# The first tiles of a transformer layer's projections: loads spaced out, two tiles on shared weight pieces, statistics moved one step ahead

### What is the reference?

```
x = x + attn(layernorm(x));  x = x + ffn(layernorm(x))       # x: (4, 2048, 2048) float32
# attn:
q    = rmsnorm(x @ w_dq, g_q) @ w_uq            # 768 -> 16 heads of 128 + 64
kv   = rmsnorm(x @ w_dkv, g_kv)                 # 512
k_nope, v = kv @ w_uk, kv @ w_uv
k_pe = apply_rope(x @ w_kr, cos, sin)           # 64, shared by the heads
cos, sin = cos/sin(outer(t, 1 / 10000 ** (arange(0, 64, 2) / 64)))
scores = (q_nope . k_nope + q_pe . k_pe) * 192 ** -0.5, causal, softmax
out  = (attn @ v) @ w_o
# ffn: w_down @ (silu(w_gate @ x) * (w_up @ x)), W = (wq - 128) * scale
```

### Which lines change?

The load of tile 1 and those of the key-value weights are issued once tile 0 has arrived, that of tile 2 once the second weight piece is there, that of tile 3 after the fourth. TensorE transposes tiles 0 and 1 first and projects both from each quarter of the weights in turn. VectorE's `stats` is divided: `moments` (mean and variance) runs three tiles ahead, `shift` (reciprocal and shift) two tiles ahead; ScalarE's `deviation` goes with the moments, and `normalise` stands first in a step of the loop over tiles 2 to 7. The angles are computed behind the statistics of tiles 0 and 1, in one wide product in place of 16 narrow ones, and with fused operations in place of pairs.

```diff
@@ sync_program
     rows(0)
     e.dma_start(out=m.pos[:, :], in_=d.pos).then_inc(*s.pos_in.dma("positions"))
+    e.wait_ge(*s.x_in[0].at(0))
     rows(1)
     e.dma_start(out=m.gkv[:, :], in_=d.g_kv_b).then_inc(*s.gkv_in.dma("g kv"))
     for n in range(2, NT):
-        if 4 <= n < 8:
+        if n < 4:
+            e.wait_ge(*s.wkvr_in[2 * n - 3].at("kvr"))
+        elif n < 8:
             e.wait_ge(*s.act.at("h", n - 4))
@@ tensor_program
-    def project_kv(n):
-
-        t.wait_ge(*s.dve.at("hT", n))
-        t.wait_ge(*s.act.at("hT", n))
-        if n >= 2:
-            t.wait_ge(*s.dve.at("kv", n - 2 if n < 9 else n - 1))
-        for c in range(16):
-            if n == 0 and c % 4 == 0:
-                t.wait_ge(*s.wkvr_in[c // 4].at("kvr"))
+    def project_kv(n, c0=0, c1=16):
+
+        if c0 == 0:
+            t.wait_ge(*s.dve.at("hT", n))
+            t.wait_ge(*s.act.at("hT", n))
+            if n >= 2:
+                t.wait_ge(*s.dve.at("kv", n - 2 if n < 9 else n - 1))
+        if n == 0:
+            t.wait_ge(*s.wkvr_in[c0 // 4].at("kvr"))
+        for c in range(c0, c1):
             i = t.matmul(kv_bank(m, n)[:, :], m.hT[n % 2][:, c, :], m.wkvr[:, c, 0:KVL], start=(c == 0), stop=(c == 15))
-        i.then_inc(*pe.up("kv", n))
+        if c1 == 16:
+            i.then_inc(*pe.up("kv", n))
...
     turn(0)
-    for n in range(8):
+    turn(1)
+    for c in range(0, 16, 4):
+        project_kv(0, c, c + 4)
+        project_kv(1, c, c + 4)
+    project_rest(0)
+    turn(2)
+    project_rest(1)
+    turn_kv(0)
+    for n in range(2, 8):
         turn(n + 1)
         project_kv(n)
         project_rest(n)
-        if n:
-            turn_kv(n - 1)
+        turn_kv(n - 1)
@@ vector_program
-    for n in range(NT):
-        v.tensor_scalar(m.ta[:, n, :], m.invf[:, :], m.pos[:, n:n + 1], None, ALU.mult).then_inc(*dve.up("angle"))
+        v.tensor_tensor(m.ta[:, :, :], m.invf[:, :].unsqueeze(1).to_broadcast([128, NT, 32]),
+                        m.pos[:, :].unsqueeze(2).to_broadcast([128, NT, 32]), ALU.mult).then_inc(*dve.up("angle"))
...
-        v.tensor_scalar(m.t1[:, :, :], m.tk[:, :, :], part, None, ALU.mult).then_inc(*dve.up("part"))
-        after()
-        v.tensor_sub(m.ta[:, :, :], m.ta[:, :, :], m.t1[:, :, :]).then_inc(*dve.up("reduced"))
+            v.scalar_tensor_tensor(m.ta[:, :, :], m.tk[:, :, :], -part, m.ta[:, :, :], ALU.mult, ALU.add).then_inc(*dve.up("reduced"))
...
-    stats(0)
+    moments(0)
+    shift(0)
+    moments(1)
+    shift(1)
+    angles()
     turned_left(0)
-    stats(1)
+    turned_left(1)
+    sine_squared()
+    moments(2)
+    shift(2)
+    sine_tables()
+    moments(3)
...
+    kv_rows(0)
+    rotate_key(0)
+    shift(3)
+    turned_left(2)
+    moments(4)
+    kv_rows(1)
+    rotate_key(1)
-    for n in range(8):
+    for n in range(2, 8):
+        shift(n + 2)
         turned_left(n + 1)
-        stats(n + 2)
+        if n < 7:
+            moments(n + 3)
         kv_rows(n)
         rotate_key(n)
...
+            moments(10)
     for n in range(8, NT):
...
-            stats(n + 2)
+            shift(n + 2)
...
         cq_rows(n)
+        if n + 3 < NT:
+            moments(n + 3)
@@ scalar_program
     deviation(0)
     normalise(0)
-    turned_right(0)
     deviation(1)
     normalise(1)
+    turned_right(0)
+    turned_right(1)
+    trig()
...
-    for n in range(8):
+    deviation(2)
+    normalise(2)
+    deviation(3)
+    kv_root(0)
+    kv_root(1)
+    normalise(3)
+    turned_right(2)
+    deviation(4)
+    kv_columns(copy, a, m, s, act, 0)
+    for n in range(2, 8):
+        normalise(n + 2)
         turned_right(n + 1)
-        deviation(n + 2)
-        normalise(n + 2)
+        if n < 7:
+            deviation(n + 3)
         kv_root(n)
-        if n:
-            kv_columns(copy, a, m, s, act, n - 1)
+        kv_columns(copy, a, m, s, act, n - 1)
```

More of the change, by code:

```diff
@@ L769, in vector_program @@
     v.tensor_scalar(m.iden[:, :], m.idif[:, :], 0.0, None, ALU.is_equal).then_inc(*dve.up("identity"))
-    v.wait_ge(*s.act.at("freq"))
-    v.wait_ge(*s.pos_in.at("positions"))
-    for n in range(NT):
-        v.tensor_scalar(m.ta[:, n, :], m.invf[:, :], m.pos[:, n:n + 1], None, ALU.mult).then_inc(*dve.up("angle"))
-    after()
-    v.tensor_scalar(m.tk[:, :, :], m.ta[:, :, :], INV2PI, None, ALU.mult).then_inc(*dve.up("turns"))
-    after()
-    v.tensor_scalar(m.tk[:, :, :], m.tk[:, :, :], MAGIC, None, ALU.add).then_inc(*dve.up("turns up"))
@@ L779, in vector_program, with angles @@
-    after()
-    v.tensor_scalar(m.tk[:, :, :], m.tk[:, :, :], -MAGIC, None, ALU.add).then_inc(*dve.up("turns whole"))
-    for part in (C_HI, C_MID, C_LO):
+    def angles():
+        v.wait_ge(*s.act.at("freq"))
+        v.wait_ge(*s.pos_in.at("positions"))
+        v.tensor_tensor(m.ta[:, :, :], m.invf[:, :].unsqueeze(1).to_broadcast([128, NT, 32]),
+                        m.pos[:, :].unsqueeze(2).to_broadcast([128, NT, 32]), ALU.mult).then_inc(*dve.up("angle"))
         after()
-        v.tensor_scalar(m.t1[:, :, :], m.tk[:, :, :], part, None, ALU.mult).then_inc(*dve.up("part"))
+        v.tensor_scalar(m.tk[:, :, :], m.ta[:, :, :], INV2PI, None, ALU.mult).then_inc(*dve.up("turns"))
@@ L784, in vector_program @@
         after()
-        v.tensor_sub(m.ta[:, :, :], m.ta[:, :, :], m.t1[:, :, :]).then_inc(*dve.up("reduced"))
-    v.wait_ge(*s.act.at("sine"))
-    v.tensor_mul(m.t1[:, :, :], m.tk[:, :, :], m.tk[:, :, :]).then_inc(*dve.up("sine squared"))
-    def stats(n):
+        v.tensor_scalar(m.tk[:, :, :], m.tk[:, :, :], MAGIC, None, ALU.add).then_inc(*dve.up("turns up"))
+        after()
+        v.tensor_scalar(m.tk[:, :, :], m.tk[:, :, :], -MAGIC, None, ALU.add).then_inc(*dve.up("turns whole"))
+        for part in (C_HI, C_MID, C_LO):
+            after()
+            v.scalar_tensor_tensor(m.ta[:, :, :], m.tk[:, :, :], -part, m.ta[:, :, :], ALU.mult, ALU.add).then_inc(*dve.up("reduced"))
@@ new lines, in sine_squared, with sine_tables @@
+    def sine_squared():
+        v.wait_ge(*s.act.at("sine"))
+        v.tensor_mul(m.t1[:, :, :], m.tk[:, :, :], m.tk[:, :, :]).then_inc(*dve.up("sine squared"))
+    def sine_tables():
+        v.wait_ge(*s.act.at("trig"))
+        v.scalar_tensor_tensor(m.tk[:, :, :], m.tk[:, :, :], 2.0, m.t2[:, :, :], ALU.mult, ALU.mult).then_inc(*dve.up("sine 2"))
+        v.tensor_scalar(m.ta[:, :, :], m.t1[:, :, :], -2.0, 1.0, ALU.mult, ALU.add).then_inc(*dve.up("cosine 2"))
+        after()
+        v.scalar_tensor_tensor(m.sin[:, :, :], m.tk[:, :, :], 2.0, m.ta[:, :, :], ALU.mult, ALU.mult).then_inc(*dve.up("sin"))
+        v.tensor_mul(m.t1[:, :, :], m.tk[:, :, :], m.tk[:, :, :]).then_inc(*dve.up("sine 2 squared"))
+        after()
+        v.tensor_scalar(m.cos[:, :, :], m.t1[:, :, :], -2.0, 1.0, ALU.mult, ALU.add).then_inc(*dve.up("cos"))
@@ L791, in stats, with moments @@
+    def moments(n):
         st = m.st[n % 3]
@@ L798, in stats, with shift @@
         v.bn_aggr(st[:, 24:26], st[:, 0:24]).then_inc(*dve.up("var", n))
+    def shift(n):
+        st = m.st[n % 3]
         v.wait_ge(*s.act.at("dev", n))
@@ L848, in value_rows @@
         v.tensor_copy(m.v[:, hg * 4:(hg + 1) * 4, kc, 0:VD], m.ps_v[0][:, :].rearrange("p (h f) -> p h f", h=4)).then_inc(*dve.up("v", n))
-    stats(0)
-    turned_left(0)
-    stats(1)
-    v.wait_ge(*s.gkv_in.at("g kv"))
[L854 to L865, removed]
-    for n in range(8):
+    moments(0)
[3 more added lines that the diff above has]
+    angles()
+    turned_left(0)
+    turned_left(1)
[4 more added lines that the diff above has]
+    moments(3)
+    v.wait_ge(*s.gkv_in.at("g kv"))
+    v.tensor_scalar(m.mask[0:64, :], m.mdif[0:64, :], 0.0, None, ALU.is_ge).then_inc(*dve.up("mask own"))
+    kv_rows(0)
[7 more added lines that the diff above has]
+        shift(n + 2)
         turned_left(n + 1)
-        stats(n + 2)
+        if n < 7:
+            moments(n + 3)
         kv_rows(n)
         rotate_key(n)
-        if n == 0:
-            v.tensor_scalar(m.mask[0:64, :], m.mdif[0:64, :], 0.0, None, ALU.is_ge).then_inc(*dve.up("mask own"))
         if n == 7:
@@ L1033, in scalar_program @@
     a.activation(m.invf[:, :], m.invfr[:, :], AF.Exp, scale=-LOG1E4_32).then_inc(*act.up("freq"))
-    a.wait_ge(*s.dve.at("reduced"))
-    a.activation(m.tk[:, :, :], m.ta[:, :, :], AF.Sin, scale=0.25).then_inc(*act.up("sine"))
     def deviation(n):
@@ L1080, in value_rows, with trig @@
         a.activation(m.v[:, hg * 4:(hg + 1) * 4, kc, 0:VD], m.ps_v[1][:, :].rearrange("p (h f) -> p h f", h=4), AF.Copy).then_inc(*act.up("v", n))
+    def trig():
+        a.wait_ge(*s.dve.at("reduced"))
+        a.activation(m.tk[:, :, :], m.ta[:, :, :], AF.Sin, scale=0.25).then_inc(*act.up("sine"))
     deviation(0)
     normalise(0)
-    turned_right(0)
     deviation(1)
     normalise(1)
+    turned_right(0)
+    turned_right(1)
+    trig()
     a.wait_ge(*s.dve.at("sine squared"))
```

(10 more changed lines are left out.)

### What does the profiler show before the change?

One profiled execution on the slowest core, in us unless ns is written; L12 is line 12 of the kernel. 1 busy time (PEld: TensorE's weight loads), 2 busy tenths in 40 slices (PEclk: granted clock), 3 DMA queues, 4 the chain that ended last, 5 costly groups with the idle time before them and its releaser, 6 DMA issues.

```text
span 1728.3 us, 26048 instructions; the slowest of 8 cores (1723.0 to 1728.3 us)
## 1 busy us (share of the span) xinstructions
PE 1601.4 (93%) x8937; PEld 801.8 (46%) x9108; DVE 630.3 (36%) x1141; ACT 451.0 (26%) x760; POOL 168.9 (10%) x513
## 2 busy tenths in 40 slices
PE   1679999988988888999999999999999999999996
PEld 1345544455555555444444444444444444444442
DVE  5545536544444443544222222222222221423322
ACT  2544425666666665222010000000100000000000
POOL 0000003222222332000000000000000000201101
PEclk9889999999999999999999999999999999999998
DMA  8741024102121114437444333344443335847542
GB/s 217 171 122 50 25 37 74 26 3 45 30 38 26 26 26 135 184 135 249 161 160 160 146 146 146 146 156 162 164 152 146 146 146 177 261 150 240 186 131 73
DMA packets 34990, 215.04 MB, mean 124 GB/s; under 512 B 5296, under 2 KB 5296, under 8 KB 13232
## 3 DMA queue, kind: packets, MB, share of 16 engines
q1 hardware_dynamic: 23840, 164.33, 26.0%
q0 software_dynamic: 11024, 49.03, 12.7%
HBM read 219.34 MB, written 16.78 MB: 137 GB/s over the span
## 4 chain that ended last, share of the span: by engine, by line
PE 86%; DVE 5%; issue 4%; ACT 2%; DMA 1%; POOL 0%; DVEq 0%; ACTq 0%; SPq 0%; POOLq 0%
PE ps_up__57 L1293 9%; PE ps_gate__56 L1293 9%; PE ps_gate__58 L1293 9%; PE ps_up__59 L1293 9%; PE ps_f__48 L664 3%; PE ps_v__28 L544 2%; PE ps_cq__30 L508 2%; PE ps_kv__27 L494 2%; PE ps_x__42 L748 2%; PE ps_y__61 L1347 1%; PE ps_y__63 L1347 1%; PE ps_y__65 L1347 1%; PE ps_y__67 L1347 1%; PE ps_y__66 L1347 1%; PE ps_y__62 L1347 1%
## 5 line engine op out<-in xcount | busy, mean ns | idle before, releaser
L1366 DVE TENSOR_SCALAR ring<-stg 128x2048 bf16<-128x2048 int32 x132 | 156.8, 1221 | 165.7 <-PE ps_y__67 L1347 131.6
L1293 PE MATMUL ps_gate__56<-h2T,ring 128*128 128x512 bf16 x688 | 154.5, 379 | 2.5 <-ACT h2T L1428 1.3
L1293 PE MATMUL ps_up__57<-h2T,ring 128*128 128x512 bf16 x691 | 154.9, 379 | 0.7
L1293 PE MATMUL ps_up__59<-h2T,ring 128*128 128x512 bf16 x690 | 154.6, 379 | 0.7
L1293 PE MATMUL ps_gate__58<-h2T,ring 128*128 128x512 bf16 x690 | 154.6, 379 | 0.7
L1398 DVE SCALAR_TENSOR_TENSOR act<-ps_up__59,sup_c__7,gate 128x1024 bf16<-128x1024 f32 x22 | 28.3, 1284 | 226.1 <-PE ps_up__59 L1293 226.1
L1398 DVE SCALAR_TENSOR_TENSOR act<-ps_up__57,sup_c__7,gate 128x1024 bf16<-128x1024 f32 x22 | 28.2, 1284 | 221.0 <-PE ps_up__57 L1293 221.0
L1293 PEld LDWEIGHTS ps_gate__56<-h2T,ring 128*128 128x128 bf16 x704 | 68.7, 98 | 84.4 <-issue 1.7
L1293 PEld LDWEIGHTS ps_up__57<-h2T,ring 128*128 128x128 bf16 x704 | 68.8, 98 | 83.1
L1293 PEld LDWEIGHTS ps_gate__58<-h2T,ring 128*128 128x128 bf16 x704 | 68.8, 98 | 83.2
L1293 PEld LDWEIGHTS ps_up__59<-h2T,ring 128*128 128x128 bf16 x704 | 68.7, 98 | 83.2
(11 more groups left out here) (317 smaller groups left out, 2583.3 us busy)
## 6 DMA issues: line engine op xcount, KB each, us to landing
stg<-wg SPq DMA_DIRECT2D x44, 1024.0 KB, 7.0
stg<-wu SPq DMA_DIRECT2D x44, 1024.0 KB, 4.8
stg<-wd SPq DMA_DIRECT2D x44, 1024.0 KB, 4.9
x<-x_oth SPq DMA_DIRECT2D x8, 1024.0 KB, 13.8
x<-x_own SPq DMA_DIRECT2D x8, 1024.0 KB, 4.8
x1t<-x_own SPq DMA_DIRECT2D x8, 1024.0 KB, 5.4
x_scr<-x1t POOLq DMA_DIRECT2D x8, 1024.0 KB, 4.5
x1r<-x_scr POOLq DMA_DIRECT2D x32, 256.0 KB, 6.4
```

The lines of the kernel that those rows point to most:

```text
L1293: i = t.matmul(pp[:, nt * 512:(nt + 1) * 512], m.ring[g % RING][:, c * 128:(c + 1) * 128], m.h2T[:, c:c + 1, nt * 512:(nt + 1) * 512], sta ...
L1366: v.tensor_scalar(m.ring[i % RING][:, :], m.stg[i % STG][:, :], -128.0, None, ALU.add).then_inc(*dve.up("cast", i))
```

### How long did it take before?

| | before |
|---|---|
| median of 3 runs | 1729.61 us (1729.39 to 1744.37) |
| profiled execution, its time | 1729.83 us |
| profiled execution, span of the slowest core | 1728.3 us |
| TensorE matmul busy | 1601.4 us, 93% |
| VectorE busy | 630.3 us, 36% |
| ScalarE busy | 451.0 us, 26% |
| TensorE busy tenths in the first four slices of 43 us | 1, 6, 7, 9 |
| DMA busy tenths in the first four slices | 8, 7, 4, 1 |

### What was expected?

TensorE was taken to bound the kernel almost from end to end, starved only at the start. 12 us from the start and 12 from the loop sum to 24, counted as 22: 1707.5 us, between 1700 and 1716.

### Did it help?

Run time went down by 0.82%.

| | before | changed |
|---|---|---|
| median of 9 runs | 1729.57 us | 1717.75 us |
| ratio to before, 95% interval | | 0.9918 [0.9892, 0.9945] |
| span of the slowest core in the profiled execution | 1728.3 us | 1716.2 us |
| tenth tile's transposes begin (slowest core) | 112.59 us | 101.21 us |

The change makes the kernel faster by 0.8%; the interval reaches from 0.55% to 1.08%. The medians are over all nine runs, three of the changed kernel's with one die at a lower clock; the ratio leaves those out, and times 1729.57 it gives 1715.4 us.

What follows compares the result with a forecast made beforehand.

Steps and rivals of the forecast that it cites:

- the start: Up to the fifth tile: earlier first rows, transposes and projections bring the fifth tile's transposes near 54 us, 12 us sooner.
- the length of a step: Fifth to tenth tile: five steps of 7 us in place of 9.38, bound by TensorE or DMA, give another 12 us.
- the DMA step: Loads of the loop: five tiles of rows and the next weights need about 35 us against five steps of 6.5 to 7.5.
- the first rows alone: At the start: with only the first rows on the queues, they land near 6 us and are transposed near 14.
- the strongest way to the other side: In each tile: later rows, behind the weights and competing with the next ones, hold back TensorE; no lead left, 1731 us.
- the slack of a step: In each tile of the loop: a few microseconds to spare, said to speak against later rows holding back TensorE.
- the lead: Behind the tenth tile: TensorE is full, so the time gained before is kept whole, 24 us, of which 22 were counted.

### Why was the prediction right in direction and too large in size?

The forecast was 1707.5 us, 22 less than before, with a range from 1700 to 1716. Measured were 1717.75 us by the medians, 2 us above the range, and 1715.4 by the ratio, just inside it; so the gain was 12 to 14 us, a little over half of the 22. Most of the chance (0.76) stood on a gain of over 1%; the 0.8% that came had 0.21.

**Main cause of the gain.** The kernel became faster by 0.8% (1729.57 to 1717.75 us; ratio 0.9918, or 14 us) for two reasons of about equal size. The start is earlier, since VectorE no longer computes the rotation's angles ahead of its first statistics and the first two tiles share the weight pieces (no run takes these two apart): projections begin at 23.6 instead of 37.5 us, and the fifth tile's transposes at 56.0 instead of 65.7. And with mean and variance a step ahead, a tile takes 7.0 us instead of 9.38. With the statistics alone put back into their old place the kernel took 1723.3 us, which splits the gain into some 6 us for the start and some 6 for the loop. One wait for rows kept the gain from being larger: the step that should have taken 7.0 us took 17.8.

**Right: the start, within 3 us.** The prediction had the first rows near 6 us (measured 6.8), the first transposes near 14 (14.3), the second tile's near 25 (22.0), the last weight piece near 31 (31.4), and the fifth tile 12 us sooner (9.7). It also named what takes a part back, the third tile's rows (VectorE waited 4.5 us for them) and the first key's rotation behind the fourth tile's statistics.

**Right by luck: the length of a step.** Steps of 7 us were predicted, and four of the five are 6.5 to 7.0. The reason given, that TensorE or DMA sets them, was wrong. TensorE's matmuls need 5.7 us a tile; with the DMA waits removed (first loads at once, constants behind the rows) the steps were still 6.99 us each, all with 1.6 us in which TensorE waited for ScalarE's copy. What sets them is a loop between VectorE and ScalarE alone. The chain of waits of that kernel goes round it tile after tile, without TensorE:

```profile
66.06 2.48 DVE st__13 L818 x4
68.63 0.28 DVE st__13 L820
...
69.19 0.68 ACT kvn__25 L1097 x2
69.95 0.30 ACT rs__17 L1099
70.35 0.17 DVE rs__17 L840
...
72.28 0.06 DVE st__13 L828
72.45 0.06 DVE hT L834
...
73.06 2.48 DVE st__14 L818 x4
```

VectorE takes the mean and variance of a tile three ahead (L818, L820). ScalarE takes that tile's root and only then, in its fixed order, squares the key projection and takes its root (L1097, L1099). VectorE waits for that root before it norms and rotates the keys, makes the shift (L828) and copies its half of the transposes (L834), and only then starts the next statistics, 7.0 us after the last. The projection that ScalarE squares at 69.19 had long been done, so TensorE is not in the loop:

```profile
62.92 3.40 PE L495 MATMUL ps_kv__27<-wkvr,hT 128*128 128x512 bf16 x15
```

**Wrong: the DMA step.** The prediction added up the loads between the start and the tenth tile, five tiles of rows and the query weights, to 35 us, found them shorter than five steps, and took it that every tile would be there in time. The sum held: the query weights took 19.8 us of the engines (47.1% of 42 us), as assumed. What failed is that a sum says nothing of the order. Tile 6's rows, asked for at 38.3 us, landed at 70.4; VectorE lay idle 10.7 us and TensorE 9.7. That one wait is most of the 12 us by which the tenth tile came later than predicted (101.2 against 89, the fifth tile's 54 and five steps of 7).

The cause is four small constants with short lines, in the queue ahead of tile 6: 0.4 MB in 512 packets, as many as four tiles of rows of 1 MB. While the query weights load, the two queues are served nearly packet for packet, however large the packets: from 52 to 58 us, 168 packets with 0.90 MB of weights against 173 with 0.16 MB of constants and rows. Each small packet takes a turn from the rows, and each turn of the weights' queue costs an engine 0.52 us (91.2% of 6 us, times 16 engines, over 168). The Trainium skill, page "DMA: Bandwidth & Descriptors", section "Queues, rings and completion order", has each engine go round between the queue rows and switch at packets. The trace agrees, with 124 against 123 and 91 against 91 packets in the run with the constants moved, and less exactly with 146 against 178 in one stretch of the changed kernel. In the kernel before, the same constants were through in 6 us, with the query weights asked for 7 us after them; the change finishes the first projection 10 us sooner, and so asks for the weights 0.3 us after them. With the query weights asked for 28 us later the constants took 11 us and tile 6 was not waited for (but tile 10 was, 8.7 us). Asked for behind tile 9's rows, the constants no longer hold up tile 6 (its wait was 1.1 us on the slowest core), and the kernel took 1712.2 us. At 32 packets on each engine and 0.52 us a turn the constants would be worth 17 us; the wait fell by 9.5 and the kernel's time by 5.5, because the rows then go beside the query weights themselves, some 8 us a tile instead of 3, and other tiles are waited for a little. With the rows limited to two tiles in flight the kernel took 1717.6 us, as before that edit, so the rows of tiles 8 and 9 were not the cause.

**Wrong: what the ordered loads bring.** The prediction credited "the first rows alone" with the early start. With all first loads issued at once and the rest kept, the first rows came at 7.25 instead of 6.8 us, and the kernel took 1712.2 us, 5 us less than with the ordered loads: the waits leave the DMA engines unused (share 0.86 against 0.96 over the first 40 us), the rows of tiles 2 to 5 and the constants behind them are asked for late, and tile 6 with them: its wait was 5.2 instead of 10.7 us with the loads at once. The prediction named later rows as the strongest way to the other side and thought the slack of a step enough; it was not. With both mended, loads at once and constants behind, no row was waited for in the loop and the kernel took 1708.2 us: 22 us less than before, the size that the prediction counted on. There the tenth tile came at 89.8 us, predicted 89.

**Right: the lead is kept.** The tenth tile came 11.4 us sooner on the slowest core (11.6 on average of the eight), the end 11.8 us by the medians.

### What carries over to other kernels?

Add up the bytes of a stage, but then go through each queue in its order and ask what stands ahead of the one load that the next engine waits for. A load of a few KB with a short line for each partition was cheap while no large load ran beside it (22 KB in 6 us); beside one in another queue it took as many turns as 1 MB of rows (128 packets each) and 31 us or more. So put it where nothing behind it is urgent. An engine that runs sooner also asks for its next load sooner: look at what that load will now meet. And when an engine's steps stay longer than its work, follow the chain of waits round one whole step before naming what sets it: here two other engines waited for each other in their fixed orders.

### What was not expected of the hardware?

- In these stretches the two queues shared the engines by packets and not by bytes or time. Beside the converting load of the query weights, the other queue had 13.0% of the engines' time with small packets in it and 39.2% with rows alone (52 to 58 us in both).
- The loads that convert float32 to bfloat16 on the way cost about twice the engine time per MB written: 7.60 MB took 37.5% of 130 us, 6.4 us a MB, against 35.7% for 15.10 MB, 3.1 us a MB. The float32 side is twice the MB written, so for each MB read the two cost the same, 3.2 and 3.1 us.
- A load issued first is nearly undisturbed by those issued right behind it: the first tile came at 7.25 us with three more tiles and the weights issued right behind it, and at 6.80 us alone (6.4 to 7.9 against 6.2 to 7.3 on the eight cores). The second tile did pay, 15.2 against 12.6 us.
